# Layer 0's attention regrouped by four heads, with its masks, its way to q and its update of the tokens rearranged

**Trace summary.** One profiled execution on the slowest core, in us unless ns is written; L12 is line 12 of the kernel. 1 busy time (PEld: TensorE's weight loads), 2 busy tenths in 40 slices (PEclk: granted clock), 3 DMA queues, 4 the chain that ended last, 5 costly groups with the idle time before them and its releaser, 6 DMA issues.

```text
span 454.7 us, 5110 instructions
## 1 busy us (share of the span) xinstructions
PE 400.9 (88%) x1680; PEld 216.3 (48%) x1680; DVE 360.4 (79%) x663; ACT 215.9 (47%) x398; POOL 108.5 (24%) x76
## 2 busy tenths in 40 slices
PE   0988999989988597998999999999999999998673
PEld 0433454677834255675677773444444344433220
DVE  4999969885989679897997879617986966449995
ACT  2864655563236645656774683521111141157780
POOL 1000004200000233343220000047684844540000
PEclk9999899989999599999999999999999999999897
DMA  7930000550039328775677530350000000000011
GB/s 278 396 155 1 2 0 0 210 196 0 1 129 322 104 64 222 209 237 159 214 232 241 215 116 1 138 233 0 1 0 0 0 0 1 1 0 0 1 48 46
DMA packets 12251, 47.45 MB, mean 104 GB/s; under 512 B 2897, under 2 KB 5434, under 8 KB 9794
## 3 DMA queue, kind: packets, MB, share of 16 engines
q1 hardware_dynamic: 11074, 43.20, 27.0%
q0 software_dynamic: 1152, 3.93, 3.8%
HBM read 44.76 MB, written 2.37 MB: 104 GB/s over the span
## 4 chain that ended last, share of the span: by engine, by line
PE 45%; DVE 29%; issue 14%; POOL 5%; DMA 4%; ACT 2%; POOLq 0%; DVEq 0%; SPq 0%
PE bank L1710 7%; PE bank L1697 6%; POOL arena L391 5%; PE bank L1574 4%; PE bank L1742 3%; PE bank L1739 3%; PE bank L1446 3%; DMA arena<-token_rows,arena 2%; PE bank L1355 2%; PE bank L1665 2%; PE bank L1490 2%; PE bank L1478 2%; PE bank L1629 1%; DMA vecs<-in_vecs 1%; DVE ekT L1319 1%
## 5 line engine op out<-in xcount | busy, mean ns | idle before, releaser
L676 ACT ACTIVATE early<-bank 128x512 f32<-128x512 f32 (+1 forms) x24 | 14.3, 597 | 86.0 <-PE bank L1710 76.6
L1574 PE MATMUL bank<-onehot,rows 128*128 128x512 f32 x192 | 52.4, 413 | 0.0
L1244 DVE TENSOR_TENSOR early<-early,bank 128x512 f32<-128x512 f32 (+1 forms) x24 | 16.4, 685 | 37.8 <-ACT early L676 34.3
L391 POOL DMA_INDIRECT arena<-token_rows,arena x24 | 30.6, 1275 | 54.4 <-PE bank L1612 48.5
L1710 PE MATMUL bank<-arena 128*128 128x512 f32 (+1 forms) x96 | 42.2, 600 | 0.1
L1574 PEld LDWEIGHTS bank<-onehot,rows 128*128 128x128 f32 x192 | 34.7, 193 | 10.3 <-issue 3.5
L1697 PE MATMUL bank<-cT,arena 128*128 128x512 f32 x80 | 37.9, 596 | 0.0
L402 POOL TENSOR_TENSOR early<-early,arena 128x512 f32<-128x512 f32 (+1 forms) x12 | 20.1, 1672 | 62.4 <-DMA arena<-pair_weights 55.6
L408 POOL TENSOR_TENSOR early<-early,arena 128x512 f32<-128x512 f32 x10 | 22.3, 2232 | 29.6 <-DVE early L1244 29.6
L1063 DVE TENSOR_SCALAR onehot<-const,arena 128x1024 fp32r<-128x1024 f32 x24 | 18.0, 754 | 10.7 <-PE bank L1574 10.3
L1710 PEld LDWEIGHTS bank<-arena 128*128 128x128 f32 (+1 forms) x96 | 15.7, 181 | 22.6 <-issue 21.2
(11 more groups left out here) (367 smaller groups left out, 858.9 us busy)
## 6 DMA issues: line engine op xcount, KB each, us to landing
arena<-in_w_gateup SPq DMA_DIRECT2D x16, 768.0 KB
arena<-in_w_down SPq DMA_DIRECT2D x8, 768.0 KB
arena<-in_wq SPq DMA_DIRECT2D x1, 2048.0 KB
arena<-in_wo SPq DMA_DIRECT2D x1, 2048.0 KB, 7.7
const<-in_const SPq DMA_DIRECT2D x1, 1688.0 KB, 10.7
arena<-in_w_upgate SPq DMA_DIRECT2D x1, 1408.0 KB, 5.8
kT<-in_kT SPq DMA_DIRECT2D x2, 512.0 KB, 4.9
xT<-in_xT SPq DMA_DIRECT2D x1, 1024.0 KB, 7.9
```

Source lines behind the costliest of these rows:

```text
L391: g.indirect_dma_start(xg[:, t % XRING, :], None, scratch[:, :], bass.IndirectOffsetOnAxis(ap=toki[:, t:t + 1].bitcast(U32), axis=0)).then ...
L1574: return mm(bank[2 * ct + ch][:], rows1[:, i % RRING, part, ct * P:(ct + 1) * P], onehot1[:, t, ch * CHUNK:(ch + 1) * CHUNK], start=False, ...
```

**Timings so far.**

| what | value |
|---|---|
| time, median of 3 (lowest to highest) | 456.92 us (455.61 to 457.77) |
| profiled execution: time, span | 456.5 us, 454.7 us |
| busy over the span: PE, DVE, ACT, POOL | 400.9, 360.4, 215.9, 108.5 us |
| 50.0 to 60.0 us: PE, DVE, ACT busy; clock | 9.09, 9.72, 5.97 us; 0.83 |
| 60.0 to 68.5 us | 8.50, 4.94, 4.72 us; 1.00 |
| 68.5 to 84.0 us | 15.50, 15.10, 8.37 us; 1.00 |
| 84.0 to 94.0 us | 9.87, 7.78, 7.33 us; 1.00 |
| 94.0 to 110.0 us | 14.06, 11.98, 7.58 us; 0.89 |
| 110.0 to 123.0 us | 13.00, 10.13, 4.06 us; 1.00 |
| 123.0 to 131.0 us | 7.03, 6.11, 1.06 us; 1.00 |
| 131.0 to 147.0 us | 13.73, 15.26, 9.12 us; 1.00 |

**Task.**

```python
    scores = jnp.einsum('btd,d->bt', hidden_states, w_router)
    _, idx = jax.lax.top_k(scores, k)
    idx = jnp.sort(idx, axis=-1)
    b = jnp.arange(B)[:, None]
    sel = hidden_states[b, idx]
    sel_scores = scores[b, idx]
    S = B * k
    x = sel.reshape(S, D)
    pos = idx.reshape(S)
    inv_freq = 1.0 / ROPE_THETA ** (jnp.arange(0, HEAD_DIM, 2, dtype=jnp.float32) / HEAD_DIM)
    ang = pos.astype(jnp.float32)[:, None] * inv_freq
    cos = jnp.concatenate([jnp.cos(ang), jnp.cos(ang)], axis=-1)[:, None, :]
    sin = jnp.concatenate([jnp.sin(ang), jnp.sin(ang)], axis=-1)[:, None, :]
    h = _rms_norm(x, ln1_w)
    q = (h @ wq + bq).reshape(S, N_HEADS, HEAD_DIM)
    kk = (h @ wk + bk).reshape(S, N_KV_HEADS, HEAD_DIM)
    v = (h @ wv + bv).reshape(S, N_KV_HEADS, HEAD_DIM)
    q = q * cos + _rotate_half(q) * sin
    kk = kk * cos + _rotate_half(kk) * sin
    rep = N_HEADS // N_KV_HEADS
    kk = jnp.repeat(kk, rep, axis=1)
    v = jnp.repeat(v, rep, axis=1)
    att = jnp.einsum('shd,thd->hst', q, kk) / np.sqrt(HEAD_DIM)
    causal = jnp.tril(jnp.ones((S, S), bool))
    att = jnp.where(causal[None], att, jnp.finfo(att.dtype).min)
    att = jax.nn.softmax(att, axis=-1)
    attn_out = jnp.einsum('hst,thd->shd', att, v).reshape(S, N_HEADS * HEAD_DIM) @ wo
    x1 = x + attn_out
    h2 = _rms_norm(x1, ln2_w)
    mlp = jax.nn.silu(h2 @ w_gate) * (h2 @ w_up) @ w_down
    processed = x1 + mlp
    gate = jax.nn.sigmoid(sel_scores).reshape(S, 1)
    gated = gate * processed + (1.0 - gate) * x
    output = hidden_states.at[b, idx].set(gated.reshape(B, k, D))
    return output

def _L1_cond_ref(r, k, v, w, u, time_emb):
    import jax, jax.numpy as jnp
    from jax import lax
...
x = x + _L0_ffn_ref(_L0_cond_ref(x, ...), ...)
x = x + _L1_ffn_ref(_L1_cond_ref(x, ...), ...)
```

**Change tried.**

- Way to q: the transposes of the place columns stand in the middle of the gathering product, the copy of the rotation table goes from VectorE to ScalarE, a square root is issued early on ScalarE, and the idle products on this stretch go or are replaced by bias products.
- Attention: the projections run in the order k, q, q, k, q, q, v, v; each group's scores start when its own banks are turned; the causal mask and the identity that adds it to PSUM are bf16; from the shares on each group passes through transposes, heads and output product on its own, mixed with the others.
- Condition of layer 1: VectorE's backward scans, `num_own`, `num`, `newton` and `quotient` are split and moved among the attention and the MLP.
- Tokens: x plus the condition is put into PSUM banks 0 to 3 by products with the identity (`keep_tokens`, three of them in place of six idle ones), the scatter accumulates onto them, ScalarE takes the gate from PSUM and copies the tokens to SBUF, and VectorE's four additions go. The MLP uses banks 4 to 7.

The diff, cut to its core (bank numbers and counts of semaphores follow from it):

```diff
@@ -75,7 +75,8 @@
 K_MINUS = K_TRI + CHUNK // 2
 K_HALF = K_MINUS + CAP // 2
 K_CAUS = K_HALF + 3
-K_TAB = K_CAUS + P
+K_IDB = K_CAUS + P // 2
+K_TAB = K_IDB + P // 2
 TABW = 192
 K_JM = K_TAB + 2 * TABW
 K_EM = K_JM + 1 + B
...
         block = ctx.enter_context(nc.Block())
 
+        QKV_ORDER = 4, 0, 1, 5, 2, 3, 6, 7
...
             def experts(g):
                 if g >= 2:
@@ -365,14 +370,13 @@
             step(g.tensor_tensor(gain[:], gain[:], reach[:], ALU.mult))
...
+                act.wait_ge(S("x_in"), 16)
                 for ct in range(CT):
-                    if l == 0:
-                        act.wait_ge(S("x_in"), 16)
-                    else:
-                        act.wait_ge(S(f"x{l}_ready"), 2 * ct + 2)
                     s.activation(cT[:, ct, :], xT[:, ct, :], ACT.Sigmoid).then_inc(S("sig_ready"), 1)
+
+            def gate1():
+                for i in range(4):
+                    ct, ch = divmod(i, 2)
+                    act.wait_ge(S("scatter0_done"), i + 1)
+                    s.activation(cT[:, ct, ch * CHUNK:(ch + 1) * CHUNK], bank[i][:], ACT.Sigmoid).then_inc(S("sig_ready"), 1)
+
+            def rows1_kept():
+                for i in range(4):
+                    ct, ch = divmod(i, 2)
+                    s.copy(xT[:, ct, ch * CHUNK:(ch + 1) * CHUNK], bank[i][:]).then_inc(S("x1_ready"), 1)
...
-                s.copy(onehotT[:, 4 * j:4 * j + 4, :], bank[6 + j][:].rearrange("p (a c) -> p a c", a=4)).then_inc(S("ohT_ready"), 1)
+                s.copy(onehotT[:, 4 * j:4 * j + 4, :], bank[(6, 0)[j]][:].rearrange("p (a c) -> p a c", a=4)).then_inc(S("ohT_ready"), 1)
+            s.activation(col0[:, 10:11], col0[:, 9:10], ACT.Sqrt)
             act.wait_ge(S("ohT_done"), 3)
             s.copy(placeT, bank[5][:, T:2 * T].rearrange("p (a c) -> p a c", a=2)).then_inc(S("ohT_ready"), 1)
             act.wait_ge(S("ssq0"), 1)
             s.activation(col0[:, 4:5], col0[:, 1:2], ACT.Sqrt, bias=col0[:, 9:10]).then_inc(S("rms0"), 1)
+            act.wait_ge(S("sel_done"), 2)
+            s.copy(cs, bank[5][:, 64:64 + TABW]).then_inc(S("gate0_ready"), 1)
             act.wait_ge(S("score0_ready"), 1)
...
-            for j in range(6):
-                act.wait_ge(S("qkT_done"), j + 1)
+            for n, j in enumerate(QKV_ORDER[:6]):
+                act.wait_ge(S("qkT_done"), n + 1)
                 s.copy(qkT[:, 4 * j:4 * j + 4, :], bank[j][:].rearrange("p (a c) -> p a c", a=4)).then_inc(S("qkT_ready"), 1)
-            for j in range(4):
+
+            def att_exp(j):
...
                 last.then_inc(S("att_exp"), 1)
-            for j in range(4):
+
+            def probs_copied(j):
                 act.wait_ge(S("probT_done"), j + 1)
+                s.copy(probT[:, 4 * j:4 * j + 4, :],
+                       bank[PROB_BANK[j]][:].rearrange("p (a c) -> p a c", a=4)).then_inc(S("probT_ready"), 1)
+
+            def heads_copied(j):
+
+            att_exp(0)
+            att_exp(1)
+            probs_copied(0)
+            att_exp(2)
+            heads_copied(0)
+            probs_copied(1)
+            att_exp(3)
+            heads_copied(1)
+            probs_copied(2)
+            probs_copied(3)
+            heads_copied(2)
+            heads_copied(3)
             act.wait_ge(S("ssq0"), 2)
             s.activation(col0[:, 5:6], col0[:, 6:7], ACT.Sqrt, bias=col0[:, 9:10]).then_inc(S("rms0"), 1)
+            s.activation(ao, bank[4][:, 0:C], ACT.Copy, scale=col0[:, 8:9]).then_inc(S("gate0_ready"), 1)
             for j in range(2):
                 act.wait_ge(S("gate0_done"), j + 1)
-                s.activation(su0[:, 4 * j:4 * j + 4, :], bank[j][:].rearrange("p (a c) -> p a c", a=4), ACT.Silu).then_inc(S("silu0"), 1)
-
-            gate(1)
+                s.activation(su0[:, 4 * j:4 * j + 4, :], bank[(4, 6)[j]][:].rearrange("p (a c) -> p a c", a=4), ACT.Silu).then_inc(S("silu0"), 1)
+
+            gate1()
+            rows1_kept()
             act.wait_ge(S("logit1_done"), 1)
...
-            def cond(l):
+            def gated(l):
                 dve.wait_ge(S("ratio_ready"), l)
-                for ct in range(CT):
-                    dve.wait_ge(S("sig_ready"), 2 * l + ct + 1)
-                    v.tensor_tensor(cT[:, ct, :], cT[:, ct, :], ratio[l % 2][:, ct, :], ALU.mult).then_inc(S("c_ready"), 1)
+                for i in range(4):
+                    ct, ch = divmod(i, 2)
+                    cc = slice(ch * CHUNK, (ch + 1) * CHUNK)
+                    dve.wait_ge(S("sig_ready"), CT + 4 * (l - 1) + i + 1)
+                    v.tensor_tensor(cT[:, ct, cc], cT[:, ct, cc], ratio[l % 2][:, ct, cc], ALU.mult).then_inc(S("c_ready"), 1)
...
-            dve.wait_ge(S("sel_done"), 2)
-            v.tensor_copy(cs, bank[5][:, 64:64 + TABW]).then_inc(S("xs_ready"), 1)
...
             forth(1, 1, 0)
-            back_again(1, 1, 0)
...
             for j in range(3):
                 att_peak(j + 1)
                 att_share(j)
+            back_again(1, 1, 0, 0, 2)
             att_share(3)
+            for ct in range(CT):
+                v.tensor_tensor(xT[:, ct, :], xT[:, ct, :], cT[:, ct, :], ALU.add).then_inc(S("c0_ready"), 1)
+            back_again(1, 1, 0, 2)
             forth(1, 1, 1)
-            back_again(1, 1, 1)
-            num_own(1, 0)
-            num_own(1, 1)
-            num(1, 0)
-            num(1, 1)
+            back_again(1, 1, 1, 0, 2)
...
             sumsq(x1, 6)
-            v.tensor_copy(ao, bank[4][:, 0:C])
...
+            back_again(1, 1, 1, 2)
+            num_own(1, 0)
+            num_own(1, 1)
             newton(1, 0)
-            newton(1, 1)
+            num(1, 0)
...
                 v.tensor_tensor(hm0[:, 4 * j:4 * j + 4, :], su0[:, 4 * j:4 * j + 4, :],
-                                bank[2 + j][:].rearrange("p (a c) -> p a c", a=4), ALU.mult).then_inc(S("hm0_ready"), 1)
+                                bank[(5, 7)[j]][:].rearrange("p (a c) -> p a c", a=4), ALU.mult).then_inc(S("hm0_ready"), 1)
                 if j == 0:
-                    for ct in range(CT):
-                        v.tensor_tensor(xT[:, ct, :], xT[:, ct, :], cT[:, ct, :], ALU.add)
-            quotient(1)
-            dve.wait_ge(S("gate0_ready"), 1)
+                    newton(1, 1)
+            num(1, 1)
+            quotient(1, 0, 2)
             dve.wait_ge(S("down0_done"), 1)
-            step(v.tensor_tensor(dl, bank[5][:, 0:C], ao, ALU.add))
-            v.tensor_scalar(dl, dl, col0[:, 8:9], None, ALU.mult).then_inc(S("dl_ready"), 1)
-
-            for i in range(4):
-                ct, ch = divmod(i, 2)
-                dve.wait_ge(S("scatter0_done"), i + 1)
-                xx = xT[:, ct, ch * CHUNK:(ch + 1) * CHUNK]
-                v.tensor_tensor(xx, xx, bank[i][:], ALU.add).then_inc(S("x1_ready"), 1)
-
-            cond(1)
+            dve.wait_ge(S("gate0_ready"), 3)
+            v.scalar_tensor_tensor(dl, bank[4][:, 0:C], col0[:, 8:9], ao, ALU.mult, ALU.add).then_inc(S("dl_ready"), 1)
+            quotient(1, 2)
+
+            gated(1)
...
-            idle(7, 1)
+            qkv_bias(7)
...
-                last = mm(bank[0][:, 0:C], onehotT[:, i, :], ctok0[:, i, :], start=(i == 0), stop=(i == NT - 1))
+                if i == NT // 2:
+                    pe.wait_ge(S("onehot_ready"), B + 1)
+                    for h in range(2):
+                        last = tr(bank[5][:, T + h * P:T + (h + 1) * P], place[:, h * P:(h + 1) * P], ident)
+                    last.then_inc(S("ohT_done"), 1)
+                last = mm(bank[6][:, 0:C], onehotT[:, i, :], ctok0[:, i, :], start=(i == 0), stop=(i == NT - 1))
             last.then_inc(S("sel_done"), 1)
-            pe.wait_ge(S("onehot_ready"), B + 1)
-            for h in range(2):
-                last = tr(bank[5][:, T + h * P:T + (h + 1) * P], place[:, h * P:(h + 1) * P], ident)
-            last.then_inc(S("ohT_done"), 1)
...
-            qkv_bias(7)
             pe.wait_ge(S("ohT_ready"), 3)
             for h in range(2):
                 last = mm(bank[5][:, 64:64 + TABW], placeT[:, h, :], table[:, h, :], start=(h == 0), stop=(h == 1))
             last.then_inc(S("sel_done"), 1)
+            qkv_bias(0)
+            pe.wait_ge(S("gate0_ready"), 1)
+            rows_to_channels(0)
             pe.wait_ge(S("xs_ready"), 1)
-            qkv_bias(0)
-            idle(6, 2)
-            rows_to_channels(0)
-            pe.wait_ge(S("xs_ready"), 2)
-            idle(5, 1)
-            qkv_bias(5)
+            qkv_bias(6)
             pe.wait_ge(S("hT0_ready"), 2)
-            for j in range(8):
+            for j in QKV_ORDER:
                 w, cc = (wq, j) if j < 4 else (wk, j - 4) if j < 6 else (wv, j - 6)
-                if j == 6:
-                    qkv_bias(6)
+                if j == 5:
+                    qkv_bias(5)
...
-                pe.wait_ge(S("qk_ready"), j + 1)
+            def rows_turned(n):
+                j = QKV_ORDER[n]
```

(147 more changed lines are left out.)

11 lines of the change are left out of this document (5 added, 6 removed).

**Outcome.** Run time went down by 0.66%.

The changed kernel takes 453.03 us (median of 10, 451.03 to 454.84) beside 455.75 us before (10, 454.12 to 457.77): ratio 0.9934, interval 0.991 to 0.9959. It is faster by 0.66%, 2.7 us, where about 9 were forecast, and lies above the range. In a later series it took 451.8 us beside 457.3: 0.9882 (0.9833 to 0.9931).

What follows compares the result with a forecast made beforehand. From the pick to layer 1's router it saw one serial path over TensorE, VectorE and ScalarE. Terms 3.7 + 4.3 + 2.4 - 2 + 1.5 = 9.9 us, 9 kept: 447.9 us, range 444.5 to 452.5.

Steps and rivals of the forecast that it cites:

- the attention: First scores to end of the output product, 22.7 us: regrouping saves an estimated 4.3 us, after ScalarE gives some back.
- the way to q: End of the gathering product to first projection, 7.2 us: needed work takes 3.5 us, so about 3.7 us go.
- scores started bank by bank: In the attention: starting scores by banks gains about 2 us of wait for the copies.
- only a quarter would stay behind the last heads: In the attention: after the last group's heads only 1.73 of the output product's 6.91 us remains.
- After the output product: Before the MLP: 4.29 us of idle products outlast the second norm, put at 1.9 us; 2.4 us go.
- The MLP stage: Second norm to row update: VectorE's num_own and num come in, the token addition leaves; about 2 us longer.
- Behind the scatter of the rows: Up to layer 1's router: four additions leave the chain, most of a 2.43 us multiplication overlaps; about 1.5 us gained.
- What the stages behind would take back: Behind layer 1's router: of 9.9 us saved, 9 kept, since later stages may not take all.
- The way to the slower side: Attention and MLP: TensorE falls to the lower clock, about 11 us more, 459 us; chance of slower 0.05.

**Why the prediction was right in sign and wrong in size.**

**Main cause.** The changed code saves 6.0 us, not the 9.9 forecast: from the pick of the rows to layer 1's router 83.2 us became 77.3. Most of the shortfall is the attention (1.7 instead of 4.3 us) and the way to q (2.2 instead of 3.7). Of the 6.0 us the profiled execution then lost 4.4 in layer 1's expert stage, whose code the change does not touch (119.8 us before, 124.2 after); TensorE's waits for gathers that came late behind the next weights add up to 6.2 us there, against 3.1 before. That pair of profiles ends 2.6 us apart; the medians lie 2.7 us apart in one series and 5.5 in another.

**The attention was the largest step that failed.** The prediction held that scores started bank by bank would gain 2 us, and that of the output product's 6.9 us only a quarter would stay behind the last heads; from these 7.2 us it came down to 4.3 for ScalarE's work without a working.
- The first exponential started 20.7 us after the first projection, against 21.0 before. Counted from there, the first scores started 1.6 us earlier, and VectorE had their maxima 1.5 us before the exponential started, but ScalarE's queue has the exponentials behind the copies of all six banks, and the last two copies waited 0.83 and 0.96 us for transposes that stood behind scores on TensorE. This is read from the trace; no run changed that order.
- A quarter did remain (1.98 us), but each quarter ahead of it had to wait too: TensorE's queue has a group's output product right behind its heads, so ScalarE's copy (0.59 us and 0.14 us of hand-over) came onto the chain for each group, and each product took 1.97 instead of 1.73 us after the wait. With the next group's heads put ahead, the stretch from the first scores' mask to the first residual addition fell from 22.98 to 20.75 us in both profiled executions, and the kernel took 0.9784 and 0.9807 of the time before, against 0.9934 and 0.9882 as changed.
- The 1.7 us that did come are for the most part another gain than the one forecast. In the kernel before, the granted clock was 0.50 from 98 to 101 us and the 32 instructions of the heads took 5.20 us; in the changed kernel it was 1.00 and they took about 3.6. That is 1.6 us, which the prediction did not count: as far as its 4.3 us are concerned, it is luck. Why the lower clock went there no run shows.

**On the way to q the prediction left out a term.** It counted 3.7 us, all of it between the end of the gathering product and the first projection, where idle products go; there 7.2 us became 3.4, as forecast. The piece ahead of it, from the pick to the end of the gathering product, it took as unchanged, and that grew by 1.6 us: the first eight instructions of the product took 3.66 us and the last eight 1.74; before, all sixteen took 3.69. TensorE's granted clock was 0.52, near its lower level of 1.2 GHz, from 56.4 to 60.1 us, where the kernel before had 0.90 from 56.0 to 61.3. The clock rose at about 57 us in two profiled executions with the code of the kernel before, and between 59.4 and 61.2 in all seven of the changed kernel and of variants that leave this piece as it is. Why it rose late is open: with one idle product added ahead of the bias product it rose later still (about 63 us, first projection 2.85 us later), and with an idle product in the bias product's place earlier (58.6 us), but there it fell again among the first projections. The Trainium skill, TensorE: Matmul & The Clock Gate, section "What's actually happening", says that the number of slow products differs between runs of one kernel; this case agrees, with the rise at about 60.0 and 61.2 us in two executions of the changed kernel.

**Three steps held.** After the output product 2.17 us went (2.4 forecast): idle products had outlasted the norm. The MLP stage grew by 1.81 us (2 forecast), by VectorE's work on layer 1's condition that was moved into it. Behind the scatter of the rows 1.74 us went (1.5 forecast), since ScalarE reads the updated tokens from PSUM and the last multiplication after it is a quarter as long.

**What the stages behind would take back was under-estimated:** 0.9 us was allowed, 4.4 were lost in that profile, and 3.2 in a second one of the changed kernel (122.9 us). The last group's rows were gathered by a DMA issued 0.5 us after the next weights; it landed 10.9 us later and TensorE idled 4.0 us. With these weights held back until the rows had landed, they took at most 4.9 us, but the time, 0.9898 of before, was not clearly below the changed kernel's: in six other profiled executions the wait for the last rows was at most 1.1 us. With the weights of groups 3 to 7 held back, no gather of the stage took more than 4.7 us, while in every other profile of the changed kernel and its variants some took 7.7 us or more; TensorE waited for none, and the stage took 115.7 us. So the overlap of gathers and weights makes the stage longer. What it costs the whole kernel is less sure: it took 0.9853 of the time before (0.9818 to 0.9887), clearly below the changed kernel's first series (0.991 to 0.9959) but not its second (0.9833 to 0.9931). The Trainium skill, DMA: Bandwidth & Descriptors, section "Queues, rings and completion order", says that each DMA engine takes turns, packet by packet, between the rings that have work; the landings fit that, 10.9 us beside the weights and 4.7 us at most without, but the turns themselves no run here shows.

**The way to the slower side did not come.** It was that TensorE without idle products falls to the lower clock through attention and MLP. In the changed kernel's profile the clock was 1.00 from 82.7 to 121.9 us; it was the kernel before that fell there. One idle product added in each of the attention's four waits made the kernel no faster (0.9897 beside 0.9882).

**Open** is whether late gathers hit the changed kernel more often than the one before: the profiled expert stages lay at 119.8 us before, and between 117.2 and 124.2 in the changed kernel and its variants without a hold; the waits for gathers were 3.1 us before, and between 1.1 and 6.2. Holding the last weights alone gained nothing in the kernel before (1.0006); holding all was not tried there.

**What to carry to other kernels.**

Where two engines hand a pipeline's groups to each other, follow both queues in program order: work is only overlapped if the next group's independent work stands ahead of the wait, and an early result is no gain while its consumer's queue has something later in front. A gain at the front of a kernel is measured at a point behind the change first, then at the end: a stage with competing transfers can return several microseconds of it, and holding a bulk load until a small urgent one has landed is a cheap test of that.

**What was not expected of the hardware.**

- With the weights of its group held, an indirect gather landed at most 4.9 us after its issue; beside them, up to 10.9 us.
- Eight instructions of the output product took 1.73 us when TensorE ran on, 1.97 us after a wait for ScalarE, both at the full clock: 0.24 us a restart, by the profile's times.
- With one more product at the lower clock, the rise to the higher level came at about 63 us, against 59.4 to 61.2 in seven executions without it. That was seen in one execution.
- The clock of TensorE fell to its lower level for 3.4 us in the kernel before (98 to 101.4 us) after waits of only 0.9 and 1.0 us.
